# Values as the stationary operand in an attention kernel: row sums by a matrix of ones, and an attention output that comes out turned

## The edit

The values become the stationary operand of `weighted`, one column tile of 32 for each of the four groups, and the turned probabilities the moving one, 256 columns at a time. A second set of products with a block of ones for the stationary operand puts the row sums beside it, on the same partitions. So the output comes out turned (head dimension on the partitions), DVE takes the reciprocal of a 128x256 block in place of 128x8 and multiplies once, and the turn, its copy, and the accumulation of sums on ACT are gone. The rows of `woT` are put in the new order on the host.

```diff
@@ ScalarE
                 act.wait_ge(s_nb, n + 1)
-                if n >= 2:
-                    act.wait_ge(s_o, 2 * n - 2)
                 for h in range(AH):
                     sl = slice(h * NKEY, (h + 1) * NKEY)
-                    nc.scalar.activation(nwt[:, s, sl], nwt[:, s, sl], ACT.Exp, bias=nb[:, s, h:h + 1], scale=SM_SCALE,
-                                         accum_out=esum[:, s, h:h + 1]).then_inc(s_exp, 1)
+                    nc.scalar.activation(nwt[:, s, sl], nwt[:, s, sl], ACT.Exp, bias=nb[:, s, h:h + 1],
+                                         scale=SM_SCALE).then_inc(s_exp, 1)
...
-                if 0 <= n - 1 < B:
-                    act.wait_ge(s_ot, n)
-                    if n >= 3:
-                        act.wait_ge(s_ao, n - 2)
-                    nc.scalar.copy(oT[:, 1 - s, :, :].rearrange("p k n -> p (k n)"), bank[:, 0, 0:DM]).then_inc(s_ote, 1)
@@ VectorE
-                    dve.wait_ge(s_exp, 8 * m + 8)
+                    dve.wait_ge(s_pv, m + 1)
+                    if m:
+                        dve.wait_ge(s_o, m)
+                    nc.vector.reciprocal(rsum, bank[:, 7, 2 * T:4 * T]).then_inc(s_dve, 1)
+                    dve.wait_ge(s_dve, step.next())
                     if m >= 2:
-                        dve.wait_ge(s_o, 2 * m - 2)
-                    nc.vector.reciprocal(ersum[:, t, :], esum[:, t, :]).then_inc(s_dve, 1)
...
-                    for c in range(2):
-                        nc.vector.tensor_tensor(o_heads[:, c], pv_heads[:, c, c], sums[:, c].unsqueeze(3).broadcast_to([P, 2, 2, HD]),
-                                                ALU.mult).then_inc(s_o, 1)
+                        dve.wait_ge(s_ao, m - 1)
+                    nc.vector.tensor_tensor(oT[:, t, :, :].rearrange("p e n -> p (e n)"), bank[:, 7, 0:2 * T], rsum,
+                                            ALU.mult).then_inc(s_o, 1)
@@ TensorE
-                if n >= 3:
-                    pe.wait_ge(s_ote, n - 2)
+                if n >= 6:
+                    pe.wait_ge(s_fin, n - 5)
...
-            def attended(n):
...
-                for h in range(AH):
-                    vs = slice(P + h // 4 * 2 * HD, P + (h // 4 + 1) * 2 * HD)
+                for to in range(2):
                     for hf, v in enumerate((kv_old, kv_new)):
-                        last = nc.tensor.matmul(bank[:, 7, h * 2 * HD:(h + 1) * 2 * HD],
-                                                tr[:, n % 2, (2 * h + hf) * P:(2 * h + hf + 1) * P],
-                                                v[:, n, vs], start=hf == 0, stop=hf == 1)
+                        for g in range(AG):
+                            rows = slice(g * HD, (g + 1) * HD)
+                            of = v[:, n, P + g * HD:P + (g + 1) * HD] if to == 0 else ones[:, 0:HD]
+                            last = nc.tensor.matmul(
+                                bank[rows, 7, to * 2 * T:(to + 1) * 2 * T].rearrange("p (e t) -> p e t", e=2), of,
+                                tr[:, n % 2, g * 512:(g + 1) * 512].rearrange("p (e f t) -> p f e t", e=2, f=2)[:, hf],
+                                start=hf == 0, stop=hf == 1)
                 last.then_inc(s_pv, 1)
```

More of the change, by code:

```diff
@@ L203, in build @@
         s_kt, s_kte, s_klo, s_sc, s_max, s_nb, s_exp = sems("kt kte klo sc max nb exp")
-        s_pt, s_pte, s_pv, s_o, s_ot, s_ote = sems("pt pte pv o ot ote")
+        s_pt, s_pte, s_pv, s_o = sems("pt pte pv o")
         s_ao, s_aoe, s_xq, s_xt, s_xte = sems("ao aoe xq xt xte")
@@ L297, in build @@
         nb = sb("nb", [P, 2, AH])
[L298 to L301, removed]
+        rsum = y_flat[:, 14592:14848]
+        oT = y_flat[:, 15104:15616].rearrange("p (s e n) -> p s e n", s=2, e=2)
         amax = sb("amax", [P, 2, B])
@@ L1261, in _ @@
                     m, t = n - 1, 1 - s
-                    dve.wait_ge(s_exp, 8 * m + 8)
-                    if m >= 2:
-                        dve.wait_ge(s_o, 2 * m - 2)
-                    nc.vector.reciprocal(ersum[:, t, :], esum[:, t, :]).then_inc(s_dve, 1)
[L1266 to L1273, removed]
-                    for c in range(2):
-                        nc.vector.tensor_tensor(o_heads[:, c], pv_heads[:, c, c], sums[:, c].unsqueeze(3).broadcast_to([P, 2, 2, HD]),
-                                                ALU.mult).then_inc(s_o, 1)
+                    dve.wait_ge(s_pv, m + 1)
[3 more added lines that the diff above has]
+                    dve.wait_ge(s_dve, step.next())
+                    if m >= 2:
+                        dve.wait_ge(s_ao, m - 1)
+                    nc.vector.tensor_tensor(oT[:, t, :, :].rearrange("p e n -> p (e n)"), bank[:, 7, 0:2 * T], rsum,
+                                            ALU.mult).then_inc(s_o, 1)
                 if 0 <= n - 4 < B:
@@ L1583, in ffn_input @@
                 pe.wait_ge(s_xq, 2 * m + 2)
-                pe.wait_ge(s_o, 2 * min(m + 2, B))
+                pe.wait_ge(s_o, min(m + 2, B))
                 for k in range(KD):
@@ L1605, in attention_out @@
             def attention_out(m):
-                pe.wait_ge(s_ote, m + 1)
+                pe.wait_ge(s_o, m + 1)
                 if m:
                     pe.wait_ge(s_xte, m)
[L1610 to L1614, removed]
+                for e in range(2):
+                    last = nc.tensor.matmul(bank[:, 7, 0:DM], oT[:, m % 2, e, :], woT[:, e, :], start=e == 0, stop=e == 1)
                 last.then_inc(s_ao, 1)
@@ L1652, in ffn_output @@
                 pe.wait_ge(s_klo, min(m + 6, B))
-                pe.wait_ge(s_ote, min(m + 3, B))
                 for c in range(FFT):
@@ L1664, in _ @@
                     ffn_input(n - 2)
-                if 0 <= n - 1 < B:
-                    attended(n - 1)
                 if n < B:
@@ L1731, in _layout @@
                                    i["L0_cond2_Wk"], i["L0_cond2_Wv"]])),
-        "woT": kt(i["L0_cond2_Wo"]),
+        "woT": c(i["L0_cond2_Wo"].T.reshape(AG, 2, HD, DM).transpose(0, 2, 1, 3).reshape(P, 2, DM)),
         "nrow": c(np.concatenate([i["L0_cond2_q_norm_scale"], i["L0_cond2_k_norm_scale"]])),
```

## The computation

```python
scores = jnp.einsum('bghtd,bgsd->bghts', qg, k_all) * SCALE   # 4 groups g of 2 heads h, d = 32
scores = jnp.where(allowed[:, None, None, :, :], scores, -jnp.inf)
p = jax.nn.softmax(scores, axis=-1)
o = jnp.einsum('bghts,bgsd->bghtd', p, v_all).reshape(Bx, H, Tx, HD)
o = o.transpose(0, 2, 1, 3).reshape(Bx, Tx, H * HD)
return jnp.einsum('bto,do->btd', o, Wo)
...
h = _bitlinear(x, w1)          # x scaled by its row's largest value and rounded
h = jax.nn.gelu(h, approximate=False)
out = _bitlinear(h, w2)
```

## The kernel as it stood

| what | value |
|---|---|
| time, median of 3 runs | 522.46 us (520.43 to 523.25) |
| the profiled execution: its time, and its span | 521.69 us, 519.6 us |
| busy share of the span: PE, DVE, ACT | 89%, 68%, 47% |
| busy in 460 to 470 us, of 10 us: PE, DVE, ACT | 8.79, 9.26, 9.36 |
| L783 exponentials, 128x256 each, x64, and the reading of their sums, x64 | 31.6 us, 12.1 us |
| L1569 turns of the attention output x16, and their copies L817 x8 | mean 305 ns, mean 368 ns |
| L1613 output product, 128x256 f32, records x32 (16 products) | 10.4 us |
| L1419, a mixer product in two column tiles of 64, 128x128 f32, records x512 (256 products) | 35.0 us busy, mean 279 ns |

### One profiled run, no edit

How to read it: one execution, slowest core, us unless ns; L and a number is a source line. 1 busy time by engine, 2 the same in 40 slices (tenths; PEclk the granted TensorE clock), 3 DMA queues, 4 the chain that set the end, 5 groups by cost and what they waited for, 6 DMA issues and landing times.

```text
span 519.6 us, 9586 instructions
## 1 busy us (share of the span) xinstructions
PE 464.0 (89%) x3515; PEld 387.0 (74%) x3522; DVE 354.5 (68%) x688; ACT 243.6 (47%) x499; POOL 159.0 (31%) x147
## 2 busy tenths in 40 slices
PE   5999999799999999999999988979981698999874
PEld 2479888689888898898988976758860587777752
DVE  0787598884755957658468467786766758788555
ACT  0253343334443444344343335343632689899921
POOL 0675999600000000000000038988835830000000
PEclk9899999999999999999999999989996599999977
DMA  7466114132151131511400053011001110000000
GB/s 258 178 166 256 42 41 161 40 120 84 41 199 40 53 149 40 191 51 41 161 0 0 3 181 126 20 44 47 11 21 32 50 34 2 12 11 12 12 10 31
DMA packets 14619, 38.64 MB, mean 74 GB/s; under 512 B 2869, under 2 KB 6457, under 8 KB 14208
## 3 DMA queue, kind: packets, MB, share of 16 engines
q1 hardware_dynamic: 13184, 35.98, 19.7%
q0 software_dynamic: 1408, 2.33, 1.9%
HBM read 36.96 MB, written 2.23 MB: 75 GB/s over the span
## 4 chain that ended last, share of the span: by engine, by line
PE 62%; DVE 14%; ACT 13%; issue 6%; DMA 2%; POOL 1%; SPq 1%; DVEq 0%; ACTq 0%; POOLq 0%
PE bank L1371 6%; PE bank L1351 6%; PE bank L1419 5%; PE bank L1353 5%; PE bank L1354 5%; PE bank L1386 4%; ACT nwt L783 3%; PE bank L1400 3%; PE bank L1399 3%; PE bank L1398 3%; PE bank L1387 3%; PE bank L1388 3%; PE bank L1410 2%; PE bank L1452 2%; PE bank L1613 2%
## 5 line engine op out<-in xcount | busy, mean ns | idle before, releaser
L544 POOL TENSOR_TENSOR ysq<-ysq 128x1024 f32<-128x1024 f32 (+2 forms) x24 | 34.8, 1452 | 212.1 <-ACT ysq L698 210.9
L937 DVE TENSOR_TENSOR_SCAN decay<-dec_b,con 128x1024 f32<-128x1024 f32 x32 | 73.5, 2339 | 0.5 <-DMA dec_b<-dec_scratch 0.5
L977 DVE TENSOR_TENSOR ysum<-bank,xd 128x512 f32<-128x512 f32 x32 | 22.1, 691 | 64.5 <-PE bank L1419 34.3
L635 ACT COPY bcT<-bank 128x512 f32<-128x512 f32 x64 | 37.5, 588 | 56.8 <-PE bank L1354 56.8
L1452 PE MATMUL bank<-woutT,y_T 128*128 128x257 f32 x256 | 58.8, 384 | 0.0
L665 ACT ACTIVATE sz<-bank 128x512 f32<-128x512 f32 x32 | 19.1, 598 | 77.5 <-PE bank L1388 68.5
L1452 PEld LDWEIGHTS bank<-woutT,y_T 128*128 128x128 f32 x256 | 48.8, 193 | 8.9 <-issue 2.5
L1351 PE MATMUL bank<-h0hi,wbc_hi 128*128 128x512 f32 x128 | 51.6, 403 | 3.7 <-DVE wbc_lo L948 3.1
L1353 PE MATMUL bank<-h0lo,wbc_hi 128*128 128x512 f32 x128 | 50.0, 390 | 0.0
L965 DVE TENSOR_TENSOR gT<-bank,decay 128x512 f32<-128x512 f32 x64 | 40.9, 683 | 13.1 <-PE bank L1371 12.8
L1354 PE MATMUL bank<-h0hi,wbc_lo 128*128 128x512 f32 x128 | 49.8, 389 | 0.0
(11 more groups left out here) (244 smaller groups left out, 1097.1 us busy)
## 6 DMA issues: line engine op xcount, KB each, us to landing
dec_b<-dec_scratch SPq DMA_DIRECT2D x32, 512.0 KB, 4.9
wbc<-in_wbc SPq DMA_DIRECT2D x8, 512.0 KB, 3.5
wxz<-in_wxz SPq DMA_DIRECT2D x8, 512.0 KB, 3.5
woutT<-in_woutT SPq DMA_DIRECT2D x1, 2080.0 KB, 11.3
x<-in_x SPq DMA_DIRECT2D x2, 512.0 KB, 4.8
kv_new<-in_w SPq DMA_DIRECT2D x1, 1024.0 KB, 7.7
w_in<-in_w SPq DMA_DIRECT2D x1, 1024.0 KB, 9.7
newkv_scratch<-kvrow SPq DMA_DIRECT2D x8, 128.0 KB, 1.7
```

The source lines that it names most:

```text
L937: nc.vector.tensor_tensor_scan(decay[:, h, :], dec_b[:, h, :], eye, 0.0, ALU.mult, ALU.add).then_inc(s_scan, 1)
```

## Expected

ACT and DVE were taken as nearly full, PE as no limit; +2 us in the full turns, -2.5 in the first turns and -0.5 in the last batches gave about -1 us: 521.5 us, range 514.5 to 526.5.

## On the chip

The edit cost 2.1% of the run time.

The changed kernel took 532.85 us (median of 4 runs, 529.47 to 534.27) against 522.27 us for the kernel before, a ratio of 1.0211 (95% interval 1.0165 to 1.0257): slower by about 10.6 us. Its profiled execution took 529.47 us, with a span of 527.6 us against 519.6 us.

What follows compares the result with a forecast made beforehand.

Steps and rivals of the forecast that it cites:

- The reciprocal's length: DVE's division: growing from 8 to 256 elements a partition, it takes about 1.75 us in place of 0.20.
- The first turns: First two turns, without a gelu: `weighted` falls from 3.79 us to 1.7 in four column tiles; -2.5 us together.
- The last batches: End of the kernel: output's turn and copy go (about 1 us), reciprocal adds 1.6, ACT is faster; -0.5 us together.
- The full turns: Some five turns, gelu to gelu: DVE takes the place of ACT, about 0.4 us longer each, +2 us.
- The loop's own price: DVE's loop from gelu through rounding, division and maxima to the next gelu: 10.6 + 1.6 = 12.2 us, against 11.85 a turn.
- The way to the other side: Reciprocal at about 1 ns an element, like plain DVE work: ACT's relief is kept each turn, time about 513 us.
- ACT's relief: Each turn on ACT: readings of sums and the copy go, freeing an estimated 1.9 us or so.

## Review

### Why the prediction was wrong

The forecast was 521.5 us, with a range up to 526.5; the kernel took 532.85. The main cause is the reciprocal of 128x256 elements that the change puts in front of PE's work of each turn: with a copy in its place, which leaves the division out, the same kernel took 517.14 us. It costs in two ways, of which the prediction saw one, the longer list of DVE. The larger was missed: PE stands still while DVE divides, and then runs part of each turn at 1.2 GHz. With that idle time filled by products that nobody reads, the kernel took 525.38 us: of the 10.6 us lost, 7.5 came back with the clock. The fill only adds work, so it can gain only by making PE faster. The kernel before was not run with such products; it had one full turn at the lower clock itself, so not all of the 7.5 us need be new.

- **The reciprocal's length: right.** From 4 to 12 elements it had grown by 6.4 ns an element, and 1.75 us was worked out for 256; the trace has 1,751 ns. The Trainium skill ("VectorE: DVE Perf Modes", First, the fixed hardware budget) says that DVE's reciprocal is an iterated divide with a repeat count of 8. If that meant 8 cycles an element at the page's 0.96 GHz, 256 elements would take an estimated 2.1 us; the measured 6.2 ns an element between 1 and 256 (164 and 1,751 ns) is less, so the count read in this way is not the price.
- **The first turns: right.** In the two turns without a gelu `weighted`, the product of probabilities and values, was on the chain at 3.79 us. Its 16 products in four column tiles were put at 1.7 us and took 1.93; -2.5 us was forecast up to the first gelu, and 2.4 us were gained.
- **The last batches: near in size.** -0.5 us was forecast, the trace has -0.3 us from the sixth gelu to the end. Its terms were not looked at one by one.
- **The full turns: here the prediction failed.** It took PE for off the path, and said that some five full turns get 0.4 us longer each, +2 us, by DVE's loop: rounding, division, maxima, then `hidden` (the first feed-forward product), table load and gelu. They got 9.7 us longer together. What the sum left out is PE's wait for the division, and that all its PE times were taken at 2.4 GHz. PE waited 0.9 us a turn for the division before (4.4 us in five waits) and 3.9 us after (15.6 us in four); the granted clock from 440 to 500 us went from 0.96 to 0.85, and PE, not the maxima, held up `hidden`: in one turn its list from the transposes to `hidden` took 5.10 us, and 3.53 with the idle time filled. The five turns took 69.07 us and, filled, 61.58: 7.5 us less, as much as the two timed medians differ, though the two profiled executions as a whole differ by 6.2 us. PE's price was in sight: the output product was put at 0.43 us, its time at 2.4 GHz, where 10.4 us for 16 products give 0.65 on average.
- **The loop's own price: near, and in part by luck.** Its rows add up to 10.54 us, not 10.6, so that 12.1 and not 12.2 us a turn follow, and +1.2 us over five turns in place of +2. With PE's idle time filled the five turns took 61.58 us against 59.36 before, +2.2 us. But only two of them, of 12.8 and 12.5 us, then ran through this loop; in the other three PE's list came last, at 2.4 GHz. And the kernel before had lost over 1 us in its first full turn (13.07 us, at the lower clock, against 11.85 in the next), which the filled kernel does not lose.
- **The reciprocal, not the new products.** Put into the kernel before, with all its old work, the long reciprocal alone made the five turns 69.14 us long, as in the changed kernel, at a clock of 0.91. The lighter products do play a part in the idle time: with the copy PE still waited 2.7 us a turn, at a clock of 0.93. How much of the clock's 7.5 us would be left with the long reciprocal and heavier products was not separated.
- **The way to the other side was slower than put.** A cheap division was said to give 513 us and gave 517. ACT's relief had been put at about 1.9 us a turn; the eight exponentials go from about 3.95 to 3.30 us, as the readings of the sums mostly overlapped, and with the copy of 0.37 us that is 1.0 us.

The Trainium skill ("TensorE: Matmul & The Clock Gate", HAM oscillation) tells of a kernel in which PE waits for transfers between bursts of products and begins each burst at the lower clock again. This trace agrees in the main, with waits for DVE in place of transfers: in each of the five full turns the clock fell to its lower level behind PE's wait for the division, in the turn after the first gelu before the first transposes and in the others within a microsecond of them; over 440 to 500 us it was 0.85, and 1.00 with the waits filled.

That moving the transposes behind the turn of the keys would help was not borne out: the time stayed at 532.45 us. PE's waits only moved, 14.5 us in place of 15.6: to another DVE operation that the keys wait for and that stands behind the division (4.5 us), to ACT's copy, the exponentials, and still the division.

### What to carry to other kernels

Before PE's work is made lighter or its wait longer, ask what clock the sum is taken at: times read at 2.4 GHz held here only where PE stayed busy, and the granted clock of the same stretch is the first row to compare after. A division that moves from one value per row to one per element is a cost of its own (256 elements: 1.75 us against 0.20), and one in front of another engine's list can cost that engine's idle time too, as it did here. When a wait is moved in one engine's list, look for the next operation there that waits on the same engine further on.

### What was not expected of the hardware

- Work for nothing made a kernel faster: 18 extra 128x512 f32 products on PE, in idle time, took 532.85 us to 525.38 us.
- The reading of an accumulated sum, 189 ns by its row, cost little in a row of exponentials: eight of them took about 3.95 us with it and 3.30 us without, 0.08 us each.
- Four f32 column tiles of 32 ran 16 products of 256 columns, 0.43 us each alone by the output product's row, in 1.93 us: about 3.6 at a time. Both times are at a granted clock of 1.00.
